# A two-layer macaron transformer on eight cores: turning the softmax weights by DMA instead of TensorE

### What is the reference?

```python
# x: (8, 2048, 1024) f32; HIDDEN = 3072; int weights times 1/127
x = x + 0.5 * ffn0(layernorm(x))
x = x + linear_attention(layernorm(x))     # layer 0, 16 heads, causal, softplus features
x = x + 0.5 * ffn0(layernorm(x))
x = x + 0.5 * ffn1(layernorm(x))
x = x + softmax_attention(layernorm(x))    # layer 1, one head of width 1024
x = x + 0.5 * ffn1(layernorm(x))

def ffn(x, wg, wu, wd):
    return (silu(x @ wg.T) * (x @ wu.T)) @ wd.T

def softmax_attention(x):
    q, k, v = x @ Wq + bq, x @ Wk + bk, x @ Wv + bv
    attn = softmax(q @ k.T / sqrt(1024))
    return attn @ v
```

### What does the change do?

P is no longer turned on TensorE. A transposing DMA transfer of 128 x 2048 writes it from PP to one of two buffers (PTB, in turn), and the copies of ScalarE and VectorE out of banks 6 and 7 are gone. The next tile's exponentials wait for that transfer to land, since PP is single. The pieces of the next Q go to banks 6 and 7. The first gate and up product of feed-forward 3 with its SiLU and multiplication stands ahead of the last product with V; its result goes to PP's place, and four of the turns of the normalised tiles (80 to 83) are issued ahead of the last P's.

```diff
--- before.py
+++ after.py
@@ -30,7 +30,7 @@
 GU = (0, 24576, 24576, 0)
 WD = (12288, 36864, 36864, 12288)
 HB = tuple(tuple(b + 2048 * h for h in range(6)) for b in (18432, 0, 0, 24576))
-HB = (HB[0], (43008, 45056, 47104, 0, 2048, 4096), HB[2], HB[3])
+HB = (HB[0], (43008, 45056, 47104, 0, 2048, 4096), HB[2], (45056,) + HB[3][1:])
 HB3 = (18432, 0, 0, 24576)
 
 WK, WQ, WV, WO = 24576, 32768, 40960, 0
@@ -38,9 +38,10 @@
 AM, OTK, OT, SBD = 18464, 19488, 20512, 50176
 
 MQ, WV1, QP, WKT, VT, WQT = 0, 43008, 8192, 16384, 24576, 8192
-BV, PTB, PP = 6144, 43008, 45056
+BV, PP = 6144, 45056
 
 XNK, TMP = 51216, 53264
+PTB = (XNK, 43008)
 
 
 C_EPS, C_BN, C_DEN, C_RDEN = 0, 4, 28, 40
@@ -74,7 +75,7 @@
         "p_os", "v_den", "v_rd", "v_norm", "v_sadd", "a_sb", "p_ot", "a_ot", "p_wo", "v_wo",
 
         "p_v1", "v_v1", "p_m", "a_m", "p_wuc", "v_wuc", "v_ub", "p_q1", "v_q1", "p_r", "v_rt",
-        "p_s", "v_mx", "v_mm", "v_mt", "v_bi", "a_p", "p_t6", "p_t7", "a_pt", "v_pt", "p_pv",
+        "p_s", "v_mx", "v_mm", "v_mt", "v_bi", "a_p", "d_pt", "p_pv",
         "v_l", "v_rl", "v_r1", "v_bqk", "v_bqb")
 
 
@@ -268,7 +269,7 @@
                     e.wait_ge(S["x_ev"], i - 1)
                 pe_turn(e, i, 6 + i % 2)
         for use, w in enumerate(ORDER):
-            if f == 1 and use < 3:
+            if f == 1 and use < 3 or f == 3 and use == 0:
                 continue
             pr = ffn_pair(f, use)
             g = w[0]
@@ -542,11 +543,10 @@
         m.then_inc(S["p_r"], 1)
 
         def pv(i):
-            e.wait_ge(S["a_pt"], i + 1)
-            e.wait_ge(S["v_pt"], i + 1)
+            e.wait_ge(S["d_pt"], 16 * (i + 1))
             for sc in range(16):
                 for half in range(2):
-                    m = e.matmul(P2[:, half * 512:half * 512 + 512], u(PTB + sc * 128, 128),
+                    m = e.matmul(P2[:, half * 512:half * 512 + 512], u(PTB[i % 2] + sc * 128, 128),
                                  u(VT + sc * 1024 + half * 512, 512),
                                  start=sc == 0, stop=sc == 15)
             m.then_inc(S["p_pv"], 1)
@@ -563,29 +563,19 @@
                                  start=ec == 0, stop=ec == 7)
                 m.then_inc(S["p_s"], 1)
             if i:
-                if j < 3 or c == 0:
-                    e.wait_ge(S["v_q1"], 8 + 2 * min(i, 12))
                 if i >= 2:
                     e.wait_ge(S["v_r1"], i - 1)
                 pv(i - 1)
-            e.wait_ge(S["a_p"], 4 * i + 4)
             if i == 0:
-                e.wait_ge(S["v_wuc"], 1)
                 e.wait_ge(S["v_rt"], 1)
-            else:
-                e.wait_ge(S["a_pt"], i)
-                e.wait_ge(S["v_pt"], i)
-            for sc in range(16):
-                m = e.transpose(bank16(6 + sc // 8)[:, (sc % 8) * 128:(sc % 8) * 128 + 128],
-                                u(PP + sc * 128, 128), IDN[:])
-                if sc == 7:
-                    m.then_inc(S["p_t6"], 1)
-            m.then_inc(S["p_t7"], 1)
             if j < 3:
                 if i:
-                    e.wait_ge(S["v_r1"], i)
-                qproj(j + 1, 2 * c, P2[:, 0:512])
-                qproj(j + 1, 2 * c + 1, P2[:, 512:1024])
+                    e.wait_ge(S["v_q1"], 8 + 2 * i)
+                qproj(j + 1, 2 * c, bank(6))
+                qproj(j + 1, 2 * c + 1, bank(7))
+        e.wait_ge(S["a_p"], 64)
+        pe_gate(e, 3, 0, ORDER[0])
+        pe_up(e, 3, 0, ORDER[0])
         e.wait_ge(S["v_r1"], 15)
         pv(15)
 
@@ -632,7 +622,7 @@
                     act_xev(e, i - 1, 6 + (i - 1) % 2)
             act_xev(e, 3, 7)
         for use, w in enumerate(ORDER):
-            if len(w) == 2 or (f == 1 and use < 3):
+            if len(w) == 2 or (f == 1 and use < 3) or (f == 3 and use == 0):
                 continue
             g, h, b = w
             act_silu(e, f, use, w)
@@ -748,7 +738,7 @@
         for i in range(NTL):
             e.wait_ge(S["v_bi"], i + 1)
             if i:
-                e.wait_ge(S["p_t7"], i)
+                e.wait_ge(S["d_pt"], 16 * i)
             if i >= 2:
                 e.wait_ge(S["v_l"], i - 1)
             for b in range(4):
@@ -757,10 +747,7 @@
                              accum_out=sm(C_SU + (i % 2) * 4 + b)).then_inc(S["a_p"], 1)
             if i:
                 act_rs(e, 80 + i - 1)
-            e.wait_ge(S["p_t6"], i + 1)
-            if i:
-                e.wait_ge(S["p_pv"], i)
-            e.activation(u(PTB, 1024), bank16(6), AF.Copy).then_inc(S["a_pt"], 1)
+        act_silu(e, 3, 0, ORDER[0])
 
     def scalar_prog(e):
         e.wait_ge(S["v_const"], 2)
@@ -1052,16 +1039,16 @@
                             op0=ALU.subtract, op1=ALU.mult).then_inc(S["v_bi"], 1)
             if i:
                 pvres(i - 1)
-            e.wait_ge(S["p_t7"], i + 1)
-            e.tensor_copy(u(PTB + 1024, 1024), bank16(7)).then_inc(S["v_pt"], 1)
+            if j < 3:
+                qev(j + 1, 2 * c, bank(6))
+                qev(j + 1, 2 * c + 1, bank(7))
             if i:
                 e.wait_ge(S["v_r1"], i)
                 dve_stats(e, 80 + i - 1)
-            if j < 3:
-                qev(j + 1, 2 * c, P2[:, 0:512])
-                qev(j + 1, 2 * c + 1, P2[:, 512:1024])
             if i:
                 dve_apply(e, 80 + i - 1)
+        e.wait_ge(S["d_pt"], 256)
+        dve_mult(e, 3, 0, ORDER[0])
         e.wait_ge(S["a_p"], 64)
         pvres(15)
         e.wait_ge(S["v_r1"], 16)
@@ -1171,7 +1158,18 @@
         turns(16, 64)
         e.wait_ge(S["v_res"], 176)
         e.dma_start(out=BVF, in_=bass.AP(bv_h, 0, [[0, 128], [1, D]])).then_inc(S["d_bv"], 16)
-        turns(64, 96)
+        turns(64, 80)
+        x_there(e, 78)
+        x_there(e, 79)
+        for i in range(NTL):
+            if i == 15:
+                turns(80, 84)
+            e.wait_ge(S["a_p"], 4 * i + 4)
+            if i >= 2:
+                e.wait_ge(S["p_pv"], i - 1)
+            e.dma_start_transpose(ap3(U, UW, PTB[i % 2], [[128, 16], [1, 128]]),
+                                  u(PP, 2048)).then_inc(S["d_pt"], 16)
+        turns(84, 96)
         for i in range(NTL):
             e.wait_ge(S["v_res"], 240 + i + 1)
             e.dma_start(out=y[i * 128:i * 128 + 128, :],
```

### Where does the old version spend its time?

How to read it: one execution, slowest core, us unless ns; L and a number is a source line. 1 busy time by engine, 2 the same in 40 slices (tenths; PEclk the granted TensorE clock), 3 DMA queues, 4 the chain that set the end, 5 groups by cost and what they waited for, 6 DMA issues and landing times.

```text
span 2792.3 us, 37563 instructions; the slowest of 8 cores (2761.4 to 2792.3 us)
## 1 busy us (share of the span) xinstructions
PE 2727.4 (98%) x13816; PEld 1264.2 (45%) x13816; DVE 1085.7 (39%) x1731; ACT 568.6 (20%) x1028; POOL 71.5 (3%) x125
## 2 busy tenths in 40 slices
PE   6999999899999999999999999999999999999999
PEld 3444444355554444444444444444444434444444
DVE  4333234566664323235422323552444421323323
ACT  3210102255553010102211010211122221011010
POOL 0000000000000000000000000000000000000000
PEclk9999999999999999999999999999999988899999
DMA  8341514400014332222824152310000152122122
GB/s 190 46 69 30 79 24 69 72 9 13 17 23 74 46 54 34 43 31 38 91 46 76 23 83 43 64 31 1 1 1 1 31 98 46 31 38 38 31 53 91
DMA packets 119903, 131.01 MB, mean 47 GB/s; under 512 B 87216, under 2 KB 87344, under 8 KB 119728
## 3 DMA queue, kind: packets, MB, share of 16 engines
q0 software_dynamic: 30064, 90.19, 20.8%
q1 hardware_dynamic: 89664, 38.42, 6.5%
HBM read 189.41 MB, written 8.39 MB: 71 GB/s over the span
## 4 chain that ended last, share of the span: by engine, by line
PE 95%; DVE 2%; DMA 2%; issue 1%; ACT 0%; SPq 0%; DVEq 0%; ACTq 0%; POOLq 0%
PE P L250 24%; PE P L259 24%; PE P L290 23%; PE P L338 6%; PE P L549 4%; PE P L561 4%; PE P L525 2%; PE P L349 2%; PE P L489 2%; PE P L504 1%; DMA R<-x 1%; PE P L416 1%; DVE SM L780 1%; DVE R L825 1%; DMA XT<-U 1%
## 5 line engine op out<-in xcount | busy, mean ns | idle before, releaser
L250 PE MATMUL P<-XT,U 128*128 128x512 bf16 x3072 | 738.2, 384 | 11.5 <-ACT XT L614 5.1
L259 PE MATMUL P<-XT,U 128*128 128x512 bf16 x3072 | 737.0, 383 | 0.0
L290 PE MATMUL P<-U 128*128 128x512 bf16 x3072 | 676.6, 383 | 0.0
L804 DVE TENSOR_TENSOR U<-U,P 128x512 bf16<-128x512 bf16 x384 | 263.9, 688 | 985.7 <-PE P L259 951.9
L623 ACT ACTIVATE U<-P 128x512 bf16<-128x512 f32 x384 | 229.2, 597 | 1634.7 <-PE P L250 1634.5
L250 PEld LDWEIGHTS P<-XT,U 128*128 128x128 bf16 x3072 | 302.4, 99 | 380.6 <-issue 47.6
L259 PEld LDWEIGHTS P<-XT,U 128*128 128x128 bf16 x3072 | 303.2, 99 | 371.0 <-issue 34.7
L290 PEld LDWEIGHTS P<-U 128*128 128x128 bf16 x3072 | 302.7, 99 | 369.3 <-issue 29.5
L825 DVE SCALAR_TENSOR_TENSOR R<-P,R 128x1024 f32<-128x1024 f32 x256 | 312.7, 1221 | 322.4 <-PE P L290 322.4
L338 PE MATMUL P<-U,XT 128*128 128x512 bf16 x768 | 183.0, 382 | 6.1 <-DVE U L867 3.9
L780 DVE BATCH_NORM_STATS2 SM<-R 128x6 f32<-128x512 f32 x192 | 123.1, 683 | 16.8 <-DMA R<-x 10.1
(11 more groups left out here) (86 smaller groups left out, 1103.0 us busy)
## 6 DMA issues: line engine op xcount, KB each, us to landing
U<-gu_h POOLq DMA_DIRECT2D x96, 512.0 KB, 6.2
U<-dn_h POOLq DMA_DIRECT2D x16, 1536.0 KB, 14.5
R<-x SPq DMA_DIRECT2D x16, 512.0 KB, 19.4
y<-R SPq DMA_DIRECT2D x16, 512.0 KB, 2.7
U<-wv_h POOLq DMA_DIRECT2D x2, 2048.0 KB, 27.0
U<-wq_h POOLq DMA_DIRECT2D x1, 2048.0 KB, 26.5
U<-wk_h POOLq DMA_DIRECT2D x1, 2048.0 KB, 25.9
U<-wo_h POOLq DMA_DIRECT2D x1, 2048.0 KB, 17.2
```

Of the source, the lines that this page charges most:

```text
L250: m = e.matmul(ffn_pair(f, use)[:, 0:512], u(c + dc * 128, 128), XT[:, dc * T + b * 512:dc * T + b * 512 + 512], start=dc == 0, stop=dc == 7)
L259: m = e.matmul(ffn_pair(f, use)[:, 512:1024], u(c + dc * 128, 128), XT[:, dc * T + b * 512:dc * T + b * 512 + 512], start=dc == 0, stop=dc ...
L290: m = e.matmul(pr[:, half * 512:half * 512 + 512], u(hid(f, g, h, b) + (i % 4) * 128, 128), u(WD[f] + h * 1024 + half * 512, 512), start=h ...
L804: e.tensor_tensor(u(hid(f, *w), 512), u(TMP + (un % 3) * 512, 512), ffn_pair(f, use)[:, 512:1024], op=ALU.mult).then_inc(S["v_h"], 1)
```

### How fast was the old version?

| what | us |
|---|---|
| time before, median of 3 | 2768.18 (2766.91 to 2770.44) |
| profiled execution, its own time | 2793.84 |
| span of the profiled core (core 3) | 2792.3 |
| spans of the eight cores | 2761.4 to 2792.3 |
| TensorE busy in that span | 2727.4 (98%) |
| VectorE busy | 1085.7 (39%) |
| ScalarE busy | 568.6 (20%) |
| matmuls of the scores (L561) and of the product with V (L549), busy | 113.1 and 115.4 |

### What happened to the run time?

New time over old: 0.990, so faster.

| | before | changed kernel |
|---|---|---|
| time, us | 2768.18 (2766.91 to 2770.44) | 2739.72 and 2742.19 |
| ratio, with its 95% interval | | 0.990 (0.9872 to 0.9929) |
| profiled execution, its own time | 2793.84 | 2739.72 |
| spans of the eight cores | 2761.4 to 2792.3 | 2730.7 to 2738.2 |
| TensorE busy in the page's span | 2727.4 | 2668.3 |

The changed kernel is about 27 us faster, inside the stated range. Some executions of most kernels, that of before too, had a die (cores 0 to 3 or 4 to 7) at a lower granted clock and are left out of all times; only the trace of the kernel with the unit put back comes from such an execution, with cores 0 to 3 undisturbed.

A forecast was written before the change was run, and what follows sets the result against it. TensorE was taken to set the pace in the second layer's attention. Savings of 18.9 + 3.2 + 7.2 - 1.5 - 4 = 23.8 us from 2768.2 gave 2744, taken as 2745 us; range 2737 to 2760 us.

The forecast's parts named there:

- The steady tiles: Attention tiles 1 to 14: 11 tiles save 1.72 us each, 18.9 us; tiles 12 to 14 save 1.06 us each, 3.2 us.
- The first tile: Tile 0: second scores begin 7.2 us earlier as Q's matmuls fill TensorE's idle time; the first P's transfer gives 1.5 us back.
- The end: End of the attention: feed-forward gate waits for four turned tiles; unit and product end near 2269.5 instead of 2265.5, losing 4 us.
- the landing of the fourth turned tile: End of the attention: queued behind weight loads, the fourth of the gate's turned tiles should land near 2257.
- The strongest way to a slower kernel: Wide transfers of P take over 15 us each, every tile waits, 16 x 3 us added, 2795 us; chance of slower 0.06.

The follow-up runs named there:

- run 32: Not a label: 32 counts matmuls. The run meant is the changed kernel with the unit back behind the last product, 2739.78 and 2740.97 us.

### Why was the prediction right, and which of its terms were off?

The prediction was 2745 us, 23.8 us saved; measured were 2739.7 and 2742.2 us, about 27 us saved.

**The main cause.** In the softmax attention TensorE sets the pace. Before the change it stood or transposed for 1.70 us, in each of tiles 1 to 11, between the product with V and the next Q. The change took out both things that filled this gap, the transposes (P, the softmax weights of a tile, is turned by DMA) and the wait for VectorE to free the PSUM banks of the product (Q has banks of its own). The tile's period fell from 18.97 to 17.27 us, and from the second scores to the last the kernel gained 21.4 us. In the first tile TensorE no longer waits 4.9 us for the exponentials and then runs slow; that gave another 7.6 us. The end of the attention lost 1.2 us. Together that is 27.7 us, and the times show about 27.

**The steady tiles: the size right, the split wrong.** The prediction took 1.06 us of transposes and 0.66 us of wait, 1.72 us for each of 11 tiles, and 1.06 us for each of three more. The total was right within 0.7 us (22.1 against 21.4). But the two are not separate costs. With Q put back into the product's banks and the transposes gone, the period was 18.97 us, just as before, and the wait had grown from 0.66 to 1.55 us: the transposes had run inside the wait. That kernel took about 2760 us. With TensorE made to transpose P beside the DMA transfer and Q in its own banks, the period was 18.16 us and the kernel took about 2763 us. So in tiles 1 to 11, with P turned by DMA in each of these kernels, taking the transposes away alone gives nothing, own banks alone give 0.8 us a tile, and both give 1.70. The 1.06 us is also the length of a group of pipelined matmuls; what it delays the next group by is 0.89 us, start to start. So the three tiles without a Q gained 0.89 us each.

**The first tile: right, but for the time of a wide transfer.** The prediction had the second scores come 7.2 us earlier, which they did (7.6), and gave 1.5 us back for the first P, whose transfer it took to last twice that of a narrow one, 6.2 us. By its own numbers (landing at 1977.0, needed at 1976.3) that would have been 0.7 us. The first P landed after 4.2 us, and TensorE did not wait. The step that failed is doubling a time most of which doesn't depend on the size: a narrow one, 128 x 1024, took 3.1 us, so the second 1024 columns cost 1.1 us. The Trainium skill, DMA: Bandwidth & Descriptors, section "Latency and other measured facts", gives 261 GB/s as a rate of DMA transposes, measured on one kernel with a non-contiguous middle dimension; the extra 256 KB would take 1.0 us by it, an estimate that the measured 1.1 us agrees with.

**The end: the right sign, the loss too large.** The changed kernel puts the first gate and up product of feed-forward 3 (the unit) ahead of the last product with V. The prediction was that this unit would have to wait for its four turned tiles, whose DMA transfers queue with weight loads, and that this would lose 4 us. TensorE did wait 6.36 us for them, and the loss was 1.2 us. The term that was off is the landing of the fourth turned tile: forecast 16.6 us after the first of these turns was issued (2240.4 to 2257), measured 13.0 us. The prediction read it from core 3 of the profile before. There the second turned tile landed at 2253.0, 1.7 us before GpSimd started its next load at 2254.68, which the prediction took for the landing, and the fourth landed 16.0 us after the first issue. On the other seven cores it was 12.7 to 13.6 us already before the change, so core 3 was the exception. What makes core 3 late is not shown. The slow matmuls moved rather than vanished: the last product went from 9.33 us to 6.85, while the gate and up product behind the wait took 3.57 and 3.01 us instead of 1.89 each. So unit and product together took 13.1 us from start to start, against 12.5 in the prediction. The mechanism is shown: with the two 512 KB loads held until the turned tiles had landed, the wait fell to 1.55 us, all matmuls ran at full speed, and the kernel took 2733 to 2737 us.

**How the misses add up.** Against the 23.8 us of the forecast the steady tiles gave 0.7 us less, the first tile 1.9 us more and the end 2.8 us more. Within rounding that makes the 27.7 us of the stretches.

**What the unit ahead is worth.** With the loads as they are, putting the unit back behind the last product shortened the stretch from the last scores to the fourth gate of feed-forward 3 from 40.49 to 36.97 us in the trace. The times, 2739.8 and 2741.0 us, don't tell it from the changed kernel; whether it would be faster there stays open. With the loads held, the unit ahead gave 32.71 us and the unit behind 33.68. So by the traces the unit ahead did not earn part of the gain as the kernel stands.

**The strongest way to a slower kernel** was that wide transfers would take over 15 us. They took 4.2 to 5.5 us. On core 0 the first had 5.6 us from its issue to the product that reads it (1972.5 to 1978.12), the second 12.5 us (1982.9 to 1995.39).

### What carries over to other kernels?

When two things fill a gap on the engine that sets the pace, ask of each what the gap would be without it alone: here work of 0.89 us stood inside a wait of 1.55 us, and only taking out both was worth 1.70 us. Before a piece of work is pulled ahead to fill a wait, list the transfers it needs and what else starts at the same moment; here two weight loads that nobody needed for some 35 us made the filler wait longer than the gap it was to fill, and a wait on GpSimd ahead of them was worth about 6 us. Don't scale the landing time of a transfer by its size; split it, by two sizes from the trace, into a fixed part and a rate. And read the landing of a transfer on several cores: here the profiled core was 3 us later than the other seven, and that made most of the forecast's error at the end.

### What did the runs show of the hardware?

- A transposing DMA transfer of 128 x 2048 bf16 landed 4.2 us after its issue on idle queues, one of 128 x 1024 after 3.1 us. Beside the weight loads four narrow ones took 13.0 us from the first issue to the last landing, without them 8.3 us (core 0).
- Behind 1.34 to 1.69 us and behind 2.35 to 2.49 us of idle time TensorE's matmuls ran at full speed on all eight cores (8 in 1.89 us, 32 in 7.07 us). Behind 3.76 us 32 of them took 8.75 us on core 0, but on core 3 of the same run 32 took 7.07 us behind 3.87 us, so the idle time alone does not decide it. Behind 6.36 us the first eight took 3.57 us. From the start of those eight to the next group are 3.36 us, 420 ns each, at a granted clock of 0.50, which is the level of 1.2 GHz; at 2239.88 and 2241.60 it is 1.72 us, 215 ns each, at 2.4 GHz. The Trainium skill, TensorE: Matmul & The Clock Gate, section "Wait — 56ns, not 53.3ns?", has 426.7 and 215.7 ns from start to start for 512 columns at the two clocks; this trace agrees within 2%.
